# A one-core graph layer over a streamed adjacency matrix: groups of nine row tiles and four slots replaced by groups of four and three slots

**Trace summary.** One profiled execution on the slowest core, in us unless ns is written; L12 is line 12 of the kernel. 1 busy time (PEld: TensorE's weight loads), 2 busy tenths in 40 slices (PEclk: granted clock), 3 DMA queues, 4 the chain that ended last, 5 costly groups with the idle time before them and its releaser, 6 DMA issues.

```text
span 639.4 us, 6456 instructions
## 1 busy us (share of the span) xinstructions
PE 512.7 (80%) x2949; PEld 223.6 (35%) x2949; DVE 47.1 (7%) x80; ACT 12.9 (2%) x32; POOL 0.7 (0%) x7
## 2 busy tenths in 40 slices
PE   0677888889787988797887888897978778897897
PEld 0233334333233333343333343332423333333346
DVE  3000002100003000021000030000300000300004
ACT  0000000000000000000000000000000000000001
POOL 0000000000000000000000000000000000000000
PEclk9989889799899978989889897988988999898899
DMA  9999999999999999999999999999999999999997
GB/s 361 438 441 422 425 443 435 417 438 443 420 431 440 436 417 438 443 420 431 440 434 420 438 443 417 434 440 434 420 438 440 417 436 440 434 418 437 422 415 309
DMA packets 11111, 272.81 MB, mean 427 GB/s; under 512 B 1632, under 2 KB 2016, under 8 KB 3168
## 3 DMA queue, kind: packets, MB, share of 16 engines
q1 hardware_dynamic: 10800, 272.63, 99.4%
q10 hardware_dynamic: 304, 0.07, 0.0%
HBM read 270.60 MB, written 2.10 MB: 426 GB/s over the span
## 4 chain that ended last, share of the span: by engine, by line
DMA 75%; PE 24%; issue 0%; SPq 0%; DVE 0%; ACT 0%; DVEq 0%
DMA ring<-adj_main_dram 64%; PE bank L194 22%; DMA ring<-adj_mid_dram 11%; PE bank L232 1%; PE bank L205 0%; SPq L135 0%; PE bank L240 0%; ACT aggT L263 0%; SPq L131 0%; SPq L126 0%; SPq L125 0%; DVE res L330 0%; ACT std_last L258 0%; DVE y_last L324 0%; DVE stats L326 0%
## 5 line engine op out<-in xcount | busy, mean ns | idle before, releaser
L194 PE MATMUL bank<-ring,x_sb 128*64 128x384 f32 x2688 | 488.5, 524 | 109.2 <-DMA ring<-adj_main_dram 98.9
L194 PEld LDWEIGHTS bank<-ring,x_sb 128*64 128x64 f32 x2688 | 200.8, 147 | 393.1 <-issue 251.7
L315 DVE SCALAR_TENSOR_TENSOR y<-bank,w_sb 128x192 f32<-128x192 f32 x21 | 7.5, 358 | 572.6 <-PE bank L205 572.6
L263 ACT COPY aggT<-bank 128x384 f32<-128x384 f32 x21 | 8.7, 487 | 569.3 <-PE bank L194 569.3
L205 PE MATMUL bank<-wagg,aggT 128*128 128x64 f32 x126 | 15.5, 277 | 4.1 <-ACT aggT L263 4.1
L205 PEld LDWEIGHTS bank<-wagg,aggT 128*128 128x128 f32 x126 | 14.6, 192 | 8.8 <-ACT aggT L263 7.5
L178 PE MATMUL bank<-ident,x_sb 128*128 128x128 f32 x1 | 0.4, 445 | 8.9 <-DMA x_sb<-x_dram 8.9
L232 PE MATMUL bank<-ring,x_sb 128*64 128x128 f32 x124 | 7.0, 273 | 0.0
L232 PEld LDWEIGHTS bank<-ring,x_sb 128*64 128x64 f32 x124 | 6.7, 137 | 0.1
L300 DVE TENSOR_TENSOR y<-y,res 128x576 f32<-128x576 f32 x7 | 5.3, 758 | 1.0
L302 DVE SCALAR_TENSOR_TENSOR y<-rowsum,y 128x576 f32<-128x576 f32 x7 | 5.3, 759 | 0.2
(11 more groups left out here) (22 smaller groups left out, 5.8 us busy)
## 6 DMA issues: line engine op xcount, KB each, us to landing
ring<-adj_main_dram SPq DMA_DIRECT2D x48, 4608.0 KB, 35.5
ring<-adj_mid_dram SPq DMA_DIRECT2D x6, 4608.0 KB, 35.6
ring<-adj_mid_dram SPq DMA_DIRECT2D x2, 2304.0 KB, 32.8
ring<-adj_mid_dram SPq DMA_DIRECT2D x4, 1152.0 KB, 29.4
x_sb<-x_dram SPq DMA_DIRECT2D x1, 2048.0 KB, 8.0
ring<-adj_last_dram SPq DMA_DIRECT2D x2, 768.0 KB, 29.8
out_dram<-res SPq DMA_DIRECT2D x1, 1152.0 KB, 15.0
ring<-adj_last_dram SPq DMA_DIRECT2D x1, 640.0 KB, 23.5
```

Source lines behind the costliest of these rows:

```text
L194: last = nc.tensor.matmul(acc[h * D:(h + 1) * D, b, 0:CHUNK], x_sb[:, j], ring[:, slot, at:at + CHUNK], start=j < 2, stop=j >= T - 2)
L263: nc.scalar.copy(aggT[:, b * CHUNK:(b + 1) * CHUNK], acc[:, b, 0:CHUNK]).then_inc(agg_copied, 1)
L315: last = nc.vector.scalar_tensor_tensor(out=y[:, b * PER_BANK:(b + 1) * PER_BANK], in0=rows_ps[:, b].rearrange("p (n d) -> p n d", d=D), s ...
```

**Timings so far.**

- time, median of 3 runs: 640.76 us (640.69 to 641.34)
- profiled execution, its time and its span: 641.63 us, 639.4 us
- TensorE matmul busy: 512.7 us, 80%
- VectorE, ScalarE busy: 47.1 us, 12.9 us
- HBM read, written: 270.60 MB, 2.10 MB
- mean rate over the span: 426 GB/s
- chain that ended last: DMA 75%, PE 24%
- mean granted TensorE clock: 0.929

**Reference program.**

```python
agg = adj @ (x @ W_agg)
y = w[:, None] * relu(agg) + (1.0 - w)[:, None] * x
out = layernorm(x + y)          # over the 64 columns, eps 1e-5
```

**Patch.** Groups are four row tiles wide (512 columns, one PSUM bank): fifteen in the loop, then one of three tiles and one of one tile, unrolled. A group of the loop is loaded in three loads of 22, 22 and 20 k-tiles, each into its own third of the buffer. The adjacency of a group now lies in memory with all 64 k-tiles of a partition in one row of 128 KB, so a load takes 44 KB or 40 KB out of each row; before, a load was one whole block with 36 KB for each partition. The last group no longer has k-tiles as weights, and the transposes and products that prepared them are gone. The stores of 18, 36 and nine tiles are one store of 63 tiles, issued once the group of three is normalised. Cut to its core:

```diff
@@ -6,19 +6,16 @@
 D = 64
 EPS = 1e-5
 HALVES = 1
-MAIN_SLOTS = 9
-MID_SLOTS = 9
+MAIN_SLOTS = 4
+MID_SLOTS = 3
 LAST_SLOTS = 1
-SUB = 8
-RING = 4
-MID_TAIL = ((4, 4), (2, 2, 2, 2))
-LAST_LOADS = (8, 12, 12, 10, 7, 5, 4, 2, 2, 2)
-EARLY_GROUPS = 2
+SUB = 64
+MAIN_LOADS = (22, 22, 20)
+MID_LOADS = (16, 12, 12, 8, 8, 4, 2, 2)
+LAST_LOADS = (10, 12, 12, 10, 7, 5, 4, 2, 2)
...
     T = x.shape[0] // P
-    G, C = adj_main.shape[:2]
+    G = adj_main.shape[0]
     MID, LAST = G, G + 1
     MID_T0 = G * MAIN_SLOTS
     LAST_T0 = MID_T0 + MID_SLOTS
-    COLS = MAIN_SLOTS * P
-    BANKS = 3
-    CHUNK = COLS // BANKS
-    PER_BANK = MAIN_SLOTS // BANKS
-    WHOLE = C - len(MID_TAIL)
-    DIRECT_J0 = T - LAST_LOADS[-1]
-    PAIRS = (T - DIRECT_J0) // 2
-    assert C * SUB == T == sum(LAST_LOADS) and LAST_T0 + LAST_SLOTS == T and C % RING == 0
-    assert DIRECT_J0 % 2 == 0 and all(sum(pieces) == SUB for pieces in MID_TAIL) and MID_SLOTS == MAIN_SLOTS
+    COLS, MID_COLS = MAIN_SLOTS * P, MID_SLOTS * P
+    C = len(MAIN_LOADS)
+    SLOT = max(MAIN_LOADS) * COLS
+    LAST_AT = T * MID_COLS
+    assert SUB == T == sum(MAIN_LOADS) == sum(MID_LOADS) == sum(LAST_LOADS) and LAST_T0 + LAST_SLOTS == T
+    assert LAST_AT + T * P <= C * SLOT and LAST_AT > (C - 1) * SLOT
...
-        ring = sb("ring", [P, RING, SUB * COLS])
+        ring = sb("ring", [P, C * SLOT])
...
+            def main_load(c, load):
+
+                j, n = sum(MAIN_LOADS[:c]), MAIN_LOADS[c]
+                sp.dma_start(ring[:, c * SLOT:c * SLOT + n * COLS], load[:, :, j:j + n].rearrange("o q s n -> (o q) (s n)")
+                             ).then_inc(loaded[c], 16)
+
             for c in range(C):
-                if c >= RING:
-
-                    sp.wait_ge(slot_free, c - RING + 1)
-                sp.dma_start(ring[:, c % RING], adj_main[0, c].rearrange("q s n -> q (s n)")).then_inc(loaded[c % RING], 16)
+                main_load(c, adj_main[0:1, 0])
             with sp.Fori(1, G) as g:
                 for c in range(C):
-                    sp.wait_ge(slot_free, g * C + (c - RING + 1))
-                    sp.dma_start(ring[:, c % RING],
-                                 adj_main[bass.ds(g, 1), c].rearrange("o q s n -> (o q) (s n)")).then_inc(loaded[c % RING], 16)
-            for c in range(C):
-                sp.wait_ge(slot_free, MID * C + c - RING + 1)
-                if c < WHOLE:
-                    sp.dma_start(ring[:, c % RING], adj_mid[c].rearrange("q s n -> q (s n)")).then_inc(loaded[c % RING], 16)
-                else:
-                    s = 0
-                    for k, n in enumerate(MID_TAIL[c - WHOLE]):
-                        sp.dma_start(ring[:, c % RING, s * COLS:(s + n) * COLS],
-                                     adj_mid[c, :, s:s + n].rearrange("q s n -> q (s n)")
-                                     ).then_inc(mid_tail_loaded[c - WHOLE][k], 16)
-                        s += n
-            early = EARLY_GROUPS * MAIN_SLOTS
-            sp.wait_ge(out_ready, EARLY_GROUPS)
-            sp.dma_start(out_rows[:, 0:early], res[:, 0:early]).then_inc(stored, 16)
-
-            sp.wait_ge(slot_free, LAST * C - RING + 1)
+
+                    sp.wait_ge(slot_free, g * C + (c + 1 - C))
+                    main_load(c, adj_main[bass.ds(g, 1), 0])
+
+            j, freed = 0, 0
+            for k, n in enumerate(MID_LOADS):
+                while freed * SLOT < (j + n) * MID_COLS:
+                    freed += 1
+                    sp.wait_ge(slot_free, (G - 1) * C + freed)
+                sp.dma_start(ring[:, j * MID_COLS:(j + n) * MID_COLS],
+                             adj_mid[0, :, j:j + n].rearrange("q s n -> q (s n)")).then_inc(mid_loaded[k], 16)
+                j += n
+            sp.wait_ge(slot_free, G * C)
             j = 0
             for k, n in enumerate(LAST_LOADS):
-                sp.dma_start(ring[:, 0, j * P:(j + n) * P],
+                sp.dma_start(ring[:, LAST_AT + j * P:LAST_AT + (j + n) * P],
                              adj_last[:, j:j + n].rearrange("q s n -> q (s n)")).then_inc(last_loaded[k], 16)
                 j += n
-            sp.wait_ge(out_ready, G)
-            sp.dma_start(out_rows[:, early:MID_T0], res[:, early:MID_T0]).then_inc(stored, 16)
             sp.wait_ge(out_ready, LAST)
-            sp.dma_start(out_rows[:, MID_T0:LAST_T0], res[:, MID_T0:LAST_T0]).then_inc(stored, 16)
+            sp.dma_start(out_rows[:, 0:LAST_T0], res[:, 0:LAST_T0]).then_inc(stored, 16)
...
+            def contract(into, at, cols, j0, n):
+
+                for s in range(n):
+                    j = j0 + s
+                    last = nc.tensor.matmul(into[j % 2 * D:(j % 2 + 1) * D, 0:cols], x_sb[:, j],
+                                            ring[:, at + s * cols:at + (s + 1) * cols], start=j < 2, stop=j >= T - 2)
                 return last
-            def turn_back(g):
-
-                pe.wait_ge(dve_step, g * DVE_GROUP + DVE_PRE)
-                for b in range(BANKS):
-                    pe.wait_ge(agg_copied, g * BANKS + (b + 1))
-                    for i in range(PER_BANK):
-                        at = (b * PER_BANK + i) * P
-                        last = nc.tensor.matmul(rows_ps[:, b, i * D:(i + 1) * D], aggT[:, at:at + P], wagg2[:],
-                                                start=True, stop=True)
-                    last.then_inc(rows_done, 1)
+            def turn_back(rows, n, copied):
+
+                pe.wait_ge(agg_copied, copied)
+                for i in range(n):
+                    last = nc.tensor.matmul(rows[:, i * D:(i + 1) * D], aggT[:, i * P:(i + 1) * P], wagg2[:], start=True, stop=True)
+                last.then_inc(rows_done, 1)
             with pe.Fori(0, G) as g:
                 for c in range(C):
-                    pe.wait_ge(loaded[c % RING], g * (16 * C // RING) + arrivals(c))
-                    contract(c % RING, c * SUB, 0, SUB).then_inc(slot_free, 1)
-                turn_back(g)
-            for c in range(WHOLE):
-                pe.wait_ge(loaded[c % RING], arrivals(MID * C + c))
-                contract(c % RING, c * SUB, 0, SUB).then_inc(slot_free, 1)
-            for i, pieces in enumerate(MID_TAIL):
-                c = WHOLE + i
-                s = 0
-                for k, n in enumerate(pieces):
-                    pe.wait_ge(mid_tail_loaded[i][k], 16)
-                    last = contract(c % RING, c * SUB, s, n)
-                    s += n
-                last.then_inc(slot_free, 1)
-
+                    pe.wait_ge(loaded[c], g * 16 + 16)
+                    contract(acc, c * SLOT, COLS, sum(MAIN_LOADS[:c]), MAIN_LOADS[c]).then_inc(slot_free, 1)
+
+                pe.wait_ge(dve_step, g * DVE_GROUP + DVE_PRE)
+                turn_back(rows_ps, MAIN_SLOTS, g + 1)
             j = 0
-            turn_back(MID)
-            for k, n in enumerate(LAST_LOADS[:-1]):
+            for k, n in enumerate(MID_LOADS):
+                pe.wait_ge(mid_loaded[k], 16)
+                last = contract(mid_acc, j * MID_COLS, MID_COLS, j, n)
+                j += n
+            last.then_inc(mid_done, 1)
+            turn_back(mid_rows, MID_SLOTS, MID + 1)
+            j = 0
+            for k, n in enumerate(LAST_LOADS):
                 pe.wait_ge(last_loaded[k], 16)
-                for s in range(n):
-                    h = (j + s) % 2
-                    last = nc.tensor.matmul(last_acc[h * D:(h + 1) * D, 0:P], x_sb[:, j + s],
-                                            ring[:, 0, (j + s) * P:(j + s + 1) * P],
-                                            start=j + s < 2, stop=j + s >= DIRECT_J0 - 2)
+                last = contract(last_acc, LAST_AT + j * P, P, j, n)
                 j += n
             last.then_inc(last_done, 1)
-            pe.wait_ge(xw_copied, 1)
-            pe.wait_ge(last_loaded[len(LAST_LOADS) - 1], 16)
-            for j in range(DIRECT_J0, T):
-                nc.tensor.matmul(last_rows, ring[:, 0, j * P:(j + 1) * P], xw[:, (j - DIRECT_J0) // 2, (j - DIRECT_J0) % 2],
-                                 start=j == DIRECT_J0, stop=False)
-
-            pe.wait_ge(agg_copied, LAST * BANKS + 1)
-            nc.tensor.matmul(last_rows, aggT[:, 0:P], wagg2[:], start=False, stop=True).then_inc(rows_done, 1)
+            turn_back(last_rows, LAST_SLOTS, LAST + 1)
...
-            def group(g):
+            with act.Fori(0, G) as g:
                 act.wait_ge(slot_free, g * C + C)
-                for b in range(BANKS):
-                    nc.scalar.copy(aggT[:, b * CHUNK:(b + 1) * CHUNK], acc[:, b, 0:CHUNK]).then_inc(agg_copied, 1)
+                nc.scalar.copy(aggT[:], acc).then_inc(agg_copied, 1)
                 std_of(std[:], varsum[:], 1.0 / D, g * DVE_GROUP + (DVE_PRE + VAR_STEP))
-            with act.Fori(0, G) as g:
-                group(g)
-
                 act.wait_ge(out_ready, g + 1)
-            group(MID)
+            act.wait_ge(mid_done, 1)
```

(92 more changed lines are left out.)

**After the run.** About level: a run takes 0.3% less time than it did.

| | before | after |
|---|---|---|
| time, median of 10 runs | 641.11 us (640.39 to 641.47) | 638.75 us (638.60 to 640.46) |
| profiled execution, its time and its span | 641.63 us, 639.4 us | 638.89 us, 637.0 us |
| rate from 20 to 560 us | 432 GB/s | 432 GB/s |

The ratio is 0.997, with an interval of 0.9961 to 0.998: 2.4 us faster. The lowest times differ by less, 1.8 us.

The account below looks back on a forecast made before the run. The DMA engines were taken to bound the kernel, with the body unchanged. The last turn-back 2.4 us sooner, less some tenths for the late store, gave net 2 us less: 638.6 us, range 636.2 to 641.2.

Parts of the forecast that it names:

- The body keeps its time: Steady stretch: same bytes at 433 GB/s, some 17 us of loads still queued at a slot's refill, so no change in time.
- The feared loss: Body loads: 44 KB pieces at a 128 KB stride read 0.5% slower, costing 3 us, about 642 us; slower given 0.11.
- The store out of the way of the last loads is worth 1.4 us: End: the first store's 0.59 MB moves behind the last loads, which land 1.4 us sooner.
- TensorE is done with the group of three 1 us after its last piece lands: Next-to-last group: products done about 1 us after its last piece lands, then turned back in about 1.5 us.
- as they land: Last group: TensorE runs through the last 4.19 MB as they land, last products at about 632.2 instead of 634.7.
- read TensorE as behind in the kernel before from 614.73 on: Kernel before, end: TensorE busy with the nine-tile group from 614.73, so the last products ran 7 us without pause, behind the loads.
- The copy that the direct k-tiles hid comes back: After the last products: the copy returns, so the last turn-back starts near 632.7, not 635.1, 2.4 us sooner.
- The late store just fits: End: the late 2.06 MB store takes 4.8 us behind the loads, ends near 636.9, may delay the last store some tenths.

**Why the prediction was right.**

The prediction was 638.6 us with a range of 636.2 to 641.2; 638.75 us was measured, 2.4 us below the 641.11 of before.

**The main cause.** The DMA engines bound both kernels, and their body did not change. The gain lies behind the landing of the next-to-last group, in two delays that the change removes together. TensorE has less to do there: a group of three is turned back in 1.35 us where nine tiles took 2.8 us. And the last loads land earlier, at 631.6 us instead of 633.4, mostly because no store stands ahead of them. The later of the two sets the end, so the whole gain needs both. With 20 tiles stored ahead of the last loads again the changed kernel took 640.04 us; with nine turn-back products instead of three it took 639.85 us; with both, 641.12 us, against 640.94 us of the kernel before on that chip. Taken as ratios to the kernel before on the same chip, these are 0.9985, 0.9985 and 0.9995 against the change's 0.997: 1.0, 1.0 and 1.6 us lost again. With the store back the changed kernel keeps 0.8 us over the kernel before (640.04 against 640.84 us), so TensorE's shorter work gives something by itself. From the other side, moving the old kernel's first store behind the loads brought nothing (641.15 against 640.84 us), as TensorE worked on until 634.0 though the loads had landed at 632.3.

The two delays don't account for all of the 2.4 us. In some executions of either kernel TensorE's clock falls behind its last long wait for a load. Those traced were among the longer ones, and the medians depend on how many there are. In the profiled one of the changed kernel with both undone (641.46 us) the fall cost 1.7 us of products. The lowest times were 640.39 us before and 638.60 us after, 1.8 us apart, and where the clock was full from 600 us on the last turn-back came 2.0 us sooner (632.48 instead of 634.50, the latter traced in the kernel before with its first store behind the loads). With both undone the lowest was 639.89 us, against 640.45 us of the kernel before on that chip: 1.3 us come back, and 0.5 us do not. That is as much as the next-to-last group's last piece lands sooner, which stays open below.

**The body keeps its time: right.** The argument was that three slots of 22 k-tiles still leave the queue some 17 us of loads, and that TensorE's slack takes the sixteen turn-backs. By the medians from issue to landing it is an estimated 14 us ahead of a load of 22 k-tiles (27.2 us less 13.3 us for its own bytes) and 18 us ahead of one of 20 (29.8 less 12.1). A load of 22 k-tiles was reckoned at 9.6 us of products, and 9.66 us were traced where the clock did not fall, 11.1 to 12.6 us where it did, still less than the 13.3 us that its bytes take. The rate from 20 to 560 us is 432 GB/s in both traces. The feared loss, pieces of 44 KB at a stride of 128 KB read 0.5% slower than whole blocks, did not occur. The Trainium skill's page "DMA: Bandwidth & Descriptors", section "Bandwidth", puts the ceiling of the SBUF ports at 435 GB/s; 432 agrees with that. The same section of the Trainium skill says that the HBM side, some 358 GB/s for a core, binds such loads, and that this is what each core gets when both cores of an HBM domain stream. Here one core ran, its 432 GB/s are above the 358, and the measurement decides; no run here has two cores.

**The store out of the way of the last loads is worth 1.4 us: right.** The traces have 1.3 us behind the next-to-last group's landing, and the run with the store back lost 1.3 us by the medians, 1.0 us by the ratios. The store issued at 589.45 before landed 33.8 us later, at 623.3: behind the last load issued ahead of it (621.9) and ahead of the first load issued behind it (596.9 + 27.6 = 624.5). So here the queue was worked off in order. By the Trainium skill, the same page, section "Queues, rings and completion order", descriptors on an engine are consumed in ring order; the trace agrees.

**TensorE is done with the group of three 1 us after its last piece lands: too short.** It took 2.0 us (621.4 to 623.38). The step missed that TensorE comes to this group behind: the loop's last load brings 20 k-tiles of 512 columns at once, 8.80 us of products from 591.95, and from there TensorE never waits for a load again. So "as they land" was wrong too: the last group's products ran 7.38 us without a pause and ended 0.5 us behind the last landing. That the products ended at 632.1, where 632.2 was said, is partly luck: the forecast had its late store take 4.8 us behind the loads and end at 636.9, which puts their landing at 632.1; they landed at 631.6, and TensorE's end 0.5 us behind them made up for it. Turning back took 1.35 us, not 1.5. The forecast also read TensorE as behind in the kernel before from 614.73 on. Its run without a wait began at 599.80 there, part of it was the fallen clock, and without that fall TensorE waited 0.63 us for the nine-wide group's last piece, as traced with the first store moved. What made it late then was the work behind that piece: 2.16 us of products, 2.8 us until it was turned back, and 7.0 us for the last group.

**The copy that the direct k-tiles hid comes back, 0.5 us instead of 0.4 from the last product to the last turn-back: too long, and a term was left out.** It was 0.42 us before (634.68 to 635.10) and 0.37 us after (632.11 to 632.48), counted from the last ordinary product. But the two k-tiles that went another way are ordinary products now, and the last group's run takes 7.38 us instead of 6.99. From its first product to the last turn-back it is 7.75 us instead of 7.41, so leaving the direct k-tiles out cost some 0.34 us, for which the forecast had no term. TensorE reached the last group 2.96 us sooner in these traces (624.73 instead of 627.69); less 0.34, that gives the 2.6 us by which the last turn-back came sooner, where 2.4 was forecast.

**The late store just fits: right.** It was issued at 628.18, some 3 us before the last load landed, and landed 8.1 us later, near 636.3, where 636.9 was forecast; the last small store was issued at 634.95, 2.6 us sooner than before, and landed 1.7 us after its issue instead of 1.5, so the span ended 2.4 us sooner. It fits only because the group ahead of it is narrow. The same single store in the kernel of nine-tile groups was ready at 633.2, left the DMA engines idle for 2 us, and made that kernel 1.1 us slower (641.92 against 640.84 us).

What stays open: the next-to-last group's last piece already lands 0.5 us sooner (621.4 instead of 621.9). The first 20 us move 397 GB/s instead of 375, which is 0.44 MB or 1.0 us; why was not tried.

**What to carry to other kernels.**

In a kernel bound by its loads, count what must still be done behind the landing of the last wide group: its last piece, its closing work and the whole backlog that this builds before the last loads. A narrow next-to-last group shortens that and makes its store ready while the queue is still full. A store moved behind the last loads pays only if the computing engine is not the later of the two; look at which wait ends last before moving it. With two such limits within some 1.5 us of each other, moving the earlier one gave nothing (641.15 against 640.84 us), and moving the later one gave only what the other left (640.04 against 640.84 us); the rest came when both moved. And before two traces are compared, look whether the clock of both is the same in the stretch that is compared.

**What the runs showed that was not expected.**

TensorE's clock decides over a microsecond of the end, and not in every execution. The windows of the first 3.4 us of the loop's last load, in the changed kernel and then in the one with nine turn-back products:

```profile
591.95:595.30 3.35, 3.35 (x16) 1.20 (x18) 0.00 (x0) 0.00 (x0) 0.00 (x0) 1.00 1.03 440
```

```profile
591.87:595.30 3.43, 3.43 (x10) 1.06 (x12) 0.00 (x0) 0.00 (x0) 0.00 (x0) 0.59 1.03 444
```

The granted clock is 1.00 (2.4 GHz) in the first and 0.59 in the second, so mostly at the lower level of 1.2 GHz; the 40 instructions took 8.80 us and 10.50 us. TensorE had waited 0.77 us for the load ahead of the first and 2.46 us ahead of the second. It is no plain rule: in the kernel before, with the third-last load of its nine-wide group cut in two, the clock stayed at 1.00 behind a wait of 2.95 us. The Trainium skill, "TensorE: Matmul & The Clock Gate", section "HAM oscillation — how this bites in real kernels", tells of waits for DMA after which the next products begin at the lower clock. The second row agrees, and the wait of 2.95 us with the clock at 1.00 does not.

The lost 1.7 us can't be caught up in the 32 us that remain. The ten times of the changed kernel lie in two groups, seven from 638.60 to 638.89 and three from 639.88 to 640.46, and such a fall in clock behind the loop's last load would explain the upper one. That is not shown, as none of those three executions was traced. In the trace of a lower one the last load of each of the 12 groups before it took either 8.80 us, behind waits of 0.8 to 0.9 us, or some 10.5 us, behind waits of 2.46 us. The kernel before has the same: the trace of its 641.63 us has the clock at 0.50 from 599.80, behind a wait of 2.91 us. The run with 20 tiles stored ahead, where TensorE waits for the last loads, has all eleven times within 0.34 us (639.78 to 640.12), which fits: there the wait for loads takes up a delay of TensorE.
